# A decoder layer on one core: the softmax exponential written as int16, GpSimd's rounding stage removed, loops written out

## The chip, the core and the metric

The kernel runs on one core of a Trainium2 chip. The metric is the device time of one execution in microseconds. The core's engines work side by side and meet at semaphores: TensorE (PE), VectorE (DVE), ScalarE (ACT), GpSimd (POOL) and SyncE (SP, which issues transfers here). Each takes its instructions strictly in its own order, so an instruction that waits holds all behind it.

## What is computed

A decoder layer on x of shape (4, 512, 512): a self-attention whose values are all quantised (16 heads of 32 columns), a recurrent WKV stage as a second attention, and a gated feed-forward stage, each followed by a residual and a layer norm. The part at issue is the softmax and its quantisation:

```python
def act_quant(x):
    scale = 127.0 / jnp.clip(jnp.max(jnp.abs(x), axis=-1, keepdims=True), EPS)
    q = jnp.clip(jnp.round(x * scale), -128.0, 127.0) / scale
    return x + jax.lax.stop_gradient(q - x)
...
scores = jnp.einsum('bhtd,bhsd->bhts', q, k) * (1.0 / math.sqrt(D))
w = act_quant(jax.nn.softmax(scores, axis=-1))
y = act_quant(jnp.einsum('bhts,bhsd->bhtd', w, v))
y = y.transpose(0, 2, 1, 3).reshape(B, T, C)
y = act_quant(bit_linear(y, Wp))
```

The largest weight of a softmax row is exp(0) over the row's sum, so a quantised weight is round(127 * exp(score - max)), a whole number from 0 to 127, times a factor of the row that can be applied later.

## The kernel before

**Stages.** Each of the four batches b goes through `attention_inputs` (projection and quantisation of q, k, v), `attention`, and `wkv`; the feed-forward stage of batch b-1 is done in slices between the steps of batch b, and that of the last batch at the end. All engines run the same sequence of functions, each its own part. b=0 and b=3 are written out, b=1 and b=2 are two passes of one loop (`Fori(1, B - 1)`) on every engine.

**Attention** handles 64 units of a batch: 4 tiles of 128 rows (t) times 16 heads. A unit is one head on 128 rows against 512 columns. The order is written by hand as slots, one for each unit i, and each engine does in slot i:

- TensorE: the scores of unit i (`score`, L838, one 128x512 product), the turning of unit i-4's weights (`turn`, L855, four 128x128 transposes), and the product of unit i-6's turned weights with v (L860, eight 128x32 products);
- VectorE: the row maximum of unit i (`row_max`, L1134), and the copy of unit i-4's turned weights from PSUM to SBUF (`unturn`, L1141);
- GpSimd: the bias of unit i (`row_bias`, L387: minus maximum times scale), then the rounding of unit i-1 (`unit`, L380);
- ScalarE: the copy of unit i-6's product (`copy_y`, L616), then the exponential of unit i with its row sum (`unit`, L608). The copy waits until unit i-4 is turned and unturned.

**Rounding.** The exponential goes in float32 to `e_row` (two buffers). GpSimd computes e * 127 + 1024 and writes it as float16, where 1024 to 2048 holds whole numbers only: that rounds. TensorE turns these float16 values, and VectorE takes off the 1024 again while it copies. `w_int` has four buffers; the rounding waits on `turned` before it overwrites one. The exponential of unit i waits on `weights_rounded` for unit i-2.

**Projection.** In the slots of tile t, each engine also does steps of the output projection of tiles t-1 and t-2 (`project`): on VectorE some twelve small steps (L1203 to L1247), on ScalarE four, on GpSimd one subtraction (L427, in slot 12), on TensorE transposes and products (L912, L921). The projection of the last tile follows behind the slots.

**Loops.** Tiles 0 and 1 of a batch are written out; tiles 2 and 3 are two passes of an inner loop (`Fori(2, NT)`). Inside loops the semaphore values and some addresses are computed by register instructions. `gx` is reduced over partitions by GpSimd's all-reduce (L348) at a batch's start.

The lines of the exponential, the rounding and the unturning:

```python
a.activation(e_row[:, k % 2, :], score_bank[:, k % 4, :], ACT.Exp, bias=exp_bias[:, k % 4:k % 4 + 1],
             scale=sc[:, at], accum_out=e_sum[:, at]).then_inc(exp_done, 1)
...
g.tensor_scalar(w_int[:, k % 4, :], e_row[:, k % 2, :], QMAX, ROUND16, ALU.mult,
                ALU.add).then_inc(weights_rounded, 1)
...
v.tensor_scalar(wT_int[:, r, :], turn16[:, r, 0:T], -ROUND16, None, ALU.add).then_inc(turned_copied, 1)
```

## Time and profile before

| | us |
|---|---|
| runs, median of 3 | 1040.39 |
| lowest, highest | 1032.44, 1040.66 |
| span of the profiled execution | 1035.0 |
| VectorE busy | 740.0 (71%) |
| TensorE busy (matmul) | 647.6 (63%) |
| ScalarE busy | 560.7 (54%) |
| GpSimd busy | 539.8 (52%) |

The span runs from the first to the last instruction of one profiled execution; the runs are timed apart from it. Busy shares are averages over stages with different limits. A row of the timeline gives the start in us from the span's start, the duration, the engine, the line in the kernel, and the tiles written and read; the brackets behind it give how long the engine was idle before and what released it.

### The profile page before, as it was taken

To read this page: it belongs to the slowest core of one execution; us is meant where nothing else is said; L and a number is where in the kernel's file an instruction comes from. 1 tells how busy PE (TensorE), PEld (TensorE's weight loads), DVE (VectorE), ACT (ScalarE), POOL (GpSimd) and SP (SyncE) were. 2 spreads that over 40 slices of the span, in tenths; PEclk is the share of its full clock that TensorE was granted. 3 is DMA by queue.
4 is the path that set the end of the run, shared out by engine and by line. 5 is a ranking of instruction groups with operands and counts; after the bars stand their busy time and mean duration, and the time that the engine had idled before them with its cause. 6 is when DMAs were issued, how large, how long until landed. Compare 5 with 4: busy or idle time off the path is not lost.

```text
span 1035.0 us, 18358 instructions
## 1 busy us (share of the span) xinstructions
PE 647.6 (63%) x5416; PEld 358.9 (35%) x5416; DVE 740.0 (71%) x1451; ACT 560.7 (54%) x1179; POOL 539.8 (52%) x793
## 2 busy tenths in 40 slices
PE   1336777204776777844576776855477777845887
PEld 0113454102334444412233444423133445423333
DVE  6376987796558897696576887598485987698124
ACT  3166886423578776513378876532368876441330
POOL 5243766463457565644255665465156766474231
PEclk9675987656898889976798877976798977976898
DMA  8800000101000000102000000102000000000001
GB/s 231 190 1 1 2 2 0 41 0 41 1 1 2 2 1 1 41 10 75 1 1 1 2 2 1 39 3 72 10 1 1 3 1 1 1 0 21 21 1 41
DMA packets 11927, 22.42 MB, mean 22 GB/s; under 512 B 1088, under 2 KB 2496, under 8 KB 11840
## 3 DMA queue, kind: packets, MB, share of 16 engines
q1 hardware_dynamic: 7056, 12.86, 3.6%
q0 software_dynamic: 2480, 4.33, 2.4%
q10 hardware_dynamic: 2304, 4.20, 1.1%
q8 instruction: 40, 0.66, 0.3%
q14 instruction: 47, 0.39, 0.1%
HBM read 21.51 MB, written 4.19 MB: 25 GB/s over the span
## 4 chain that ended last, share of the span: by engine, by line
DVE 26%; issue 26%; PE 25%; POOL 13%; ACT 8%; DMA 1%; ACTq 1%; DVEq 1%; POOLq 0%; SPq 0%
PE bank L984 8%; DVE neg_max L1134 5%; PE turn_bank L855 4%; DVE wide L1141 4%; PE bank L921 2%; POOL wide L441 2%; PE turn_bank L860 2%; PE bank L998 2%; POOL arena L445 2%; PE score_bank L838 2%; DVE wide L1113 2%; DVE raw_max L1105 1%; POOL arena L451 1%; POOL wide L380 1%; ACT wide L608 1%
## 5 line engine op out<-in xcount | busy, mean ns | idle before, releaser
L608 ACT ACTIVATE wide<-score_bank,exp_bias,sc 128x512 f32<-128x512 f32 x256 | 199.6, 780 | 42.5 <-POOL exp_bias L387 31.2
L380 POOL TENSOR_SCALAR wide<-wide 128x512 f16<-128x512 f32 x256 | 163.0, 637 | 66.4 <-PE turn_bank L860 23.6
L1134 DVE TENSOR_REDUCE neg_max<-score_bank 128x1 f32<-128x512 f32 x256 | 173.1, 680 | 26.5 <-PE score_bank L838 25.7
L855 PE MATMUL turn_bank<-ident,wide 128*128 128x128 f16 x1024 | 121.7, 253 | 87.6 <-ACT rows L616 80.9
L855 PEld LDWEIGHTS turn_bank<-ident,wide 128*128 128x128 f16 x1024 | 76.8, 112 | 172.4 <-ACT rows L616 90.9
L1141 DVE TENSOR_SCALAR wide<-turn_bank 128x512 f16<-128x512 f16 x256 | 106.7, 417 | 33.9 <-PE turn_bank L860 31.8
L998 PE MATMUL bank<-dT,hT 128*128 128x512 f16 x352 | 84.7, 405 | 47.1 <-DVE o_tile L1376 37.2
L984 PE MATMUL bank<-x2T,gT 128*128 128x512 f16 x352 | 91.4, 407 | 10.3 <-ACT arena L668 4.3
L860 PE MATMUL turn_bank<-v_pair,wide 128*128 128x32 f16 x2048 | 96.5, 182 | 0.0
L493 POOL TENSOR_TENSOR hT<-o_tile,hT 128x512 f16<-128x512 f32 x44 | 51.5, 1171 | 78.2 <-ACT hT L727 78.2
L984 PE MATMUL bank<-x2T,uT 128*128 128x512 f16 x352 | 85.2, 386 | 7.1 <-DVE o_tile L1367 7.1
L860 PEld LDWEIGHTS turn_bank<-v_pair,wide 128*128 128x128 f16 x2048 | 88.1, 103 | 1.9 <-ACT rows L616 0.7
L436 POOL TENSOR_TENSOR rstd<-var_eps,minus_half 128x1 f32<-128x1 f32 x48 | 30.4, 636 | 105.4 <-DVE var_eps L1256 105.4
L387 POOL TENSOR_TENSOR exp_bias<-neg_max,sc 128x1 f32<-128x1 f32 x256 | 50.8, 199 | 61.0 <-DVE neg_max L1134 33.1
L1367 DVE SCALAR_TENSOR_TENSOR o_tile<-bank,us_n,o_tile 128x512 f32<-128x512 f32 x44 | 33.0, 749 | 68.2 <-POOL hT L493 54.7
L838 PE MATMUL score_bank<-kT,qT_even 128*128 128x512 f16 x128 | 58.4, 456 | 22.3 <-ACT wide L608 19.9
L998 PEld LDWEIGHTS bank<-dT,hT 128*128 128x128 f16 x352 | 35.8, 103 | 95.2 <-DVE o_tile L1376 38.7
L616 ACT COPY rows<-turn_bank 128x32 f32<-128x32 f32 (+1 forms) x256 | 46.5, 182 | 38.8 <-DVE wide L1141 36.7
L691 ACT CAST arena<-x_rows 128x512 f16<-128x512 f32 x16 | 9.8, 616 | 98.4 <-DVE x_rows L1262 98.4
L816 PE MATMUL score_bank<-ternT,rows 128*128 128x512 f16 x192 | 53.8, 428 | 12.5 <-DVE wide L1113 8.8
L829 PE MATMUL turn_bank<-ident,rows 128*128 128x128 f16 x64 | 8.2, 268 | 80.5 <-POOL rows L340 75.4
L362 POOL TENSOR_SCALAR arena<-wide 128x1024 f16<-128x1024 f32 x16 | 32.0, 1998 | 50.2 <-ACT wide L587 50.2
(163 smaller groups left out, 1449.7 us busy)
## 6 DMA issues: line engine op xcount, KB each, us to landing
x_in<-x SPq DMA_DIRECT2D x4, 1024.0 KB, 5.3
arena<-wT SPq DMA_DIRECT2D x4, 1024.0 KB, 10.8
vT<-ctxT SPq DMA_DIRECT2D x4, 1024.0 KB, 5.3
out<-o_tile ACTq DMA_DIRECT2D x16, 256.0 KB, 2.0
gT<-gateT POOLq DMA_DIRECT2D x1, 1408.0 KB, 10.4
uT<-upT POOLq DMA_DIRECT2D x1, 1408.0 KB, 19.0
dT<-downT POOLq DMA_DIRECT2D x1, 1408.0 KB, 30.2
ds<-down_s SPq DMA_DIRECT2D x1, 256.0 KB, 13.8
```

The source lines that it names most:

```text
L380: g.tensor_scalar(w_int[:, k % 4, :], e_row[:, k % 2, :], QMAX, ROUND16, ALU.mult, ALU.add).then_inc(weights_rounded, 1)
L387: g.tensor_tensor(exp_bias[:, k % 4:k % 4 + 1], neg_max[:, k % 4:k % 4 + 1], sc[:, bass.ds(unit_index(i), 1)], ALU.mult).then_inc(bias_don ...
L493: g.tensor_tensor(hT[:, k, 1, :], hidden, hT[:, k, 0, :], ALU.subtract).then_inc(hidden_pair_ready, 1)
L608: a.activation(e_row[:, k % 2, :], score_bank[:, k % 4, :], ACT.Exp, bias=exp_bias[:, k % 4:k % 4 + 1], scale=sc[:, at], accum_out=e_sum[: ...
L816: last = te.matmul(score_bank[:, w + t % 2, :], xT[:, t % 2, c * P:(c + 1) * P], ternT[:, w, c, :], start=(c == 0), stop=(c == NC - 1))
L838: te.matmul(score_bank[:, k % 4, :], q[:, bass.ds(pair * T + tile_of(i) * P, P)], kT[:, pair, :], start=True, stop=True).then_inc(scores_d ...
L855: last = te.transpose(turn16[:, r, c * P:(c + 1) * P], w_int[:, k % 4, c * P:(c + 1) * P], ident16[:])
L860: last = te.matmul(turn_bank[:, r, C // 2:C // 2 + HD], wT_int[:, r, c * P:(c + 1) * P], v_pair[:, c, head, half, :], start=(c == 0 and ha ...
L984: last = te.matmul(bank[:], weights[:, g % NC, k * P:(k + 1) * P], x2T[:, g, :], start=(g == 0), stop=(g == 2 * NC - 1))
L998: last = te.matmul((FG, FU)[t % 2][:], hT[:, i, half, t * P:(t + 1) * P], dT[:, i, :], start=(i == 0 and half == 0), stop=(i == NI - 1 and ...
L1134: v.tensor_reduce(neg_max[:, k % 4:k % 4 + 1], score_bank[:, k % 4, :], AX.X, ALU.max, negate=True).then_inc(max_done, 1)
L1141: v.tensor_scalar(wT_int[:, r, :], turn16[:, r, 0:T], -ROUND16, None, ALU.add).then_inc(turned_copied, 1)
```

## The change

GpSimd's rounding (`unit` in its program) and the semaphore `weights_rounded` are gone. The bias gets ln 127 added, in the same GpSimd instruction, which becomes a `tensor_scalar` of two steps. ScalarE writes the exponential, now 127 times as large, straight to `w_int` as int16; it waits on `turned` for the buffer itself. TensorE turns the same bytes, named as float16, and VectorE reads the turned bytes as int16 and converts them to float16 in a copy. The row sum is 127 times as large too, which `VALUE_UNIT` takes up. `e_row` is gone. And all loops, outer and inner, are Python loops, so that every instruction is written out with constants for its waits and addresses.

```diff
-        e_row = wide[:, 0:2, :]
-        w_int = wide[:, 2:4, :].bitcast(F16).rearrange("p a (s c) -> p (a s) c", s=2)
+        w_int = wide[:, 0:2, :].bitcast(I16).rearrange("p a (s c) -> p (a s) c", s=2)
...
+        turn_int = turn_bank[:, :, :].bitcast(I16)
...
-            def unit(b, i):
-                k = ring(i)
-                pool.wait_ge(exp_done, number(b, i) + 1)
-
-                if due(turn_number(b, i) - 3):
-                    pool.wait_ge(turned, turn_number(b, i) - 3)
-                apart(pool, pool_passed)
-                g.tensor_scalar(w_int[:, k % 4, :], e_row[:, k % 2, :], QMAX, ROUND16, ALU.mult,
-                                ALU.add).then_inc(weights_rounded, 1)
...
-                g.tensor_tensor(exp_bias[:, k % 4:k % 4 + 1], neg_max[:, k % 4:k % 4 + 1], sc[:, bass.ds(unit_index(i), 1)],
-                                ALU.mult).then_inc(bias_done, 1)
+                g.tensor_scalar(exp_bias[:, k % 4:k % 4 + 1], neg_max[:, k % 4:k % 4 + 1], sc[:, bass.ds(unit_index(i), 1)],
+                                LOG_QMAX, ALU.mult, ALU.add).then_inc(bias_done, 1)
...
-                with pool.Fori(2, NT) as t:
+                for t in range(2, NT):
...
-            with pool.Fori(1, B - 1) as b:
+            for b in range(1, B - 1):
...
-                if due(number(b, i) - 1):
-                    act.wait_ge(weights_rounded, number(b, i) - 1)
-                a.activation(e_row[:, k % 2, :], score_bank[:, k % 4, :], ACT.Exp, bias=exp_bias[:, k % 4:k % 4 + 1],
+                if due(turn_number(b, i) - 3):
+                    act.wait_ge(turned, turn_number(b, i) - 3)
+                a.activation(w_int[:, k % 4, :], score_bank[:, k % 4, :], ACT.Exp, bias=exp_bias[:, k % 4:k % 4 + 1],
...
-                    pe.wait_ge(weights_rounded, number(b, i) + 1)
+                    pe.wait_ge(exp_done, number(b, i) + 1)
...
-                        last = te.transpose(turn16[:, r, c * P:(c + 1) * P], w_int[:, k % 4, c * P:(c + 1) * P], ident16[:])
+                        last = te.transpose(turn16[:, r, c * P:(c + 1) * P], w_int[:, k % 4, c * P:(c + 1) * P].bitcast(F16), ident16[:])
...
-                in_setup(v.tensor_scalar(s_value[:], w_scale[:, V:V + 1], 1.0 / (KV_RANGE * QMAX), None, ALU.mult))
+                in_setup(v.tensor_scalar(s_value[:], w_scale[:, V:V + 1], VALUE_UNIT / KV_RANGE, None, ALU.mult))
...
-                v.tensor_scalar(wT_int[:, r, :], turn16[:, r, 0:T], -ROUND16, None, ALU.add).then_inc(turned_copied, 1)
+                v.tensor_copy(wT_int[:, r, :], turn_int[:, r, 0:T]).then_inc(turned_copied, 1)
```

The same two loop lines change on every engine (on SyncE the outer one alone).

GpSimd's order at the end of tile 1 and the start of tile 2 of batch 0 (L387 the bias, L380 the rounding, both of `wide` or into `exp_bias`; L427 the projection's subtraction). Before:

```order
L387 TENSOR_TENSOR exp_bias<-neg_max,sc 128x1
L380 TENSOR_SCALAR wide<-wide 128x512
L427 TENSOR_TENSOR arena<-arena 128x512
L387 TENSOR_TENSOR exp_bias<-neg_max,sc 128x1
L380 TENSOR_SCALAR wide<-wide 128x512
...
L400 UNCONDITIONAL_BRANCH
L400 ISA
L387 ISA
L387 TENSOR_TENSOR exp_bias<-neg_max,sc 128x1
L378 REGISTER_ALU
L380 TENSOR_SCALAR wide<-wide 128x512
```

And in the change, with all four subtractions of a batch but the last:

```order
L378 TENSOR_SCALAR exp_bias<-neg_max,sc 128x1 x29
L415 TENSOR_TENSOR arena<-arena 128x512
L378 TENSOR_SCALAR exp_bias<-neg_max,sc 128x1 x16
L415 TENSOR_TENSOR arena<-arena 128x512
L378 TENSOR_SCALAR exp_bias<-neg_max,sc 128x1 x16
L415 TENSOR_TENSOR arena<-arena 128x512
L378 TENSOR_SCALAR exp_bias<-neg_max,sc 128x1 x3
```

The biases stand in one run, with the three subtractions where they were; roundings, branches and register instructions are gone.

VectorE's order in slots 7 and 8 of the looped tiles (L1134 the maximum, L1141 the unturning, the rest the projection's steps). Before:

```order
L1134 TENSOR_REDUCE neg_max<-score_bank 128x1
L1444 REGISTER_ALU
L1212 TENSOR_TENSOR y_real<-y_max,y_scale 128x16
L1141 TENSOR_SCALAR wide<-turn_bank 128x512
L1444 REGISTER_ALU
L1215 TENSOR_SCALAR y_real<-y_real 128x16
L1444 REGISTER_ALU
L1216 TENSOR_REDUCE y_top<-y_real 128x1
L1217 RECIPROCAL y_inv<-y_real 128x16
```

And in the change:

```order
L1122 TENSOR_REDUCE neg_max<-score_bank 128x1
L1200 TENSOR_TENSOR y_real<-y_max,y_scale 128x16
L1129 CAST wide<-turn_bank 128x512
L1203 TENSOR_SCALAR y_real<-y_real 128x16
L1204 TENSOR_REDUCE y_top<-y_real 128x1
L1205 RECIPROCAL y_inv<-y_real 128x16
```

The work stands in the same order; the unturning is a CAST, and the register instructions have gone.

## Rows read from the trace of the kernel before

**Rows 1.** Windows, tiles of b=1: length, busy us of PE, PEld, DVE, ACT, POOL, granted clock.

```profile
313.29:329.81 16.52, 12.60 (x169) 7.52 (x170) 14.16 (x29) 14.62 (x44) 12.17 (x30) 0.85 0.00 1
329.81:351.79 21.98, 15.75 (x218) 10.11 (x218) 20.08 (x46) 18.40 (x52) 15.39 (x35) 0.84 0.01 3
351.79:376.06 24.27, 18.05 (x222) 11.84 (x223) 19.82 (x50) 18.22 (x54) 13.79 (x31) 0.72 0.01 2
376.06:398.25 22.19, 14.52 (x214) 9.70 (x210) 19.30 (x49) 17.41 (x52) 14.38 (x32) 0.92 0.00 0
```

**Rows 2.** Groups of the page: line, engine, operation, tiles, shapes, count, busy us, mean ns, idle.

```profile
L608 ACT ACTIVATE wide<-score_bank,exp_bias,sc 128x512 f32<-128x512 f32 x256 | 199.6, 780 | 42.5 <-POOL exp_bias L387 31.2
...
L380 POOL TENSOR_SCALAR wide<-wide 128x512 f16<-128x512 f32 x256 | 163.0, 637 | 66.4 <-PE turn_bank L860 23.6 <-ACT wide L608 21.3 <-issue 6.6
...
L1134 DVE TENSOR_REDUCE neg_max<-score_bank 128x1 f32<-128x512 f32 x256 | 173.1, 680 | 26.5 <-PE score_bank L838 25.7
...
L1141 DVE TENSOR_SCALAR wide<-turn_bank 128x512 f16<-128x512 f16 x256 | 106.7, 417 | 33.9 <-PE turn_bank L860 31.8 <-PE turn_bank L855 0.8
...
L387 POOL TENSOR_TENSOR exp_bias<-neg_max,sc 128x1 f32<-128x1 f32 x256 | 50.8, 199 | 61.0 <-DVE neg_max L1134 33.1 <-issue 6.8 <-ACT wide L608 5.8
```

**Rows 3.** Timeline, ScalarE, plain part of b=1: start us, us, engine, line, operation, tiles.

```profile
330.79 0.78 ACT L608 ACTIVATE wide<-score_bank,exp_bias,sc 128x512 f32<-128x512 f32 x1
...
331.46 0.19 ACT L608 ACTIVATION_READ_ACCUMULATOR wide<-score_bank,exp_bias,sc 128x1 f32 x1
...
331.87 0.78 ACT L608 ACTIVATE wide<-score_bank,exp_bias,sc 128x512 f32<-128x512 f32 x1
...
332.85 0.78 ACT L608 ACTIVATE wide<-score_bank,exp_bias,sc 128x512 f32<-128x512 f32 x1
```

**Rows 4.** Timeline, GpSimd, the same stretch.

```profile
331.92 0.62 POOL L380 TENSOR_SCALAR wide<-wide 128x512 f16<-128x512 f32 x1
...
332.62 0.19 POOL L387 TENSOR_TENSOR exp_bias<-neg_max,sc 128x1 f32<-128x1 f32 x1
```

**Rows 5.** Timeline, ScalarE, two exponentials with no wait between, b=1 tile 2.

```profile
366.67 0.78 ACT L608 ACTIVATE wide<-score_bank,exp_bias,sc 128x512 f32<-128x512 f32 x1
...
367.60 0.78 ACT L608 ACTIVATE wide<-score_bank,exp_bias,sc 128x512 f32<-128x512 f32 x1
```

**Rows 6.** Timeline, GpSimd, slots 12 and 13 of tile 3 of b=1.

```profile
394.02 1.15 POOL L427 TENSOR_TENSOR arena<-arena 128x512 f16<-128x512 f32 x1
...
395.13 0.19 POOL L387 TENSOR_TENSOR exp_bias<-neg_max,sc 128x1 f32<-128x1 f32 x1
```

**Rows 7.** Timeline, ScalarE, the exponential behind that bias; idle time and its releaser in brackets.

```profile
395.53 0.78 ACT L608 ACTIVATE wide<-score_bank,exp_bias,sc 128x512 f32<-128x512 f32 x1 [1.48 <-POOL exp_bias L387]
```

**Rows 8.** Groups of two projection steps on VectorE: busy us, mean ns.

```profile
L1226 DVE TENSOR_TENSOR arena<-rows,y_quant 128x512 f32<-128x512 f32 x16 | 12.4, 775 | 0.1
...
L1228 DVE TENSOR_SCALAR y_rel<-y_real,y_topinv 128x16 f32<-128x16 f32 x16 | 6.5, 408 | 0.0
```

**Rows 9.** The same two lines by source: count, ns min/median/max, first and last start, shapes.

```profile
L1226 DVE TENSOR_TENSOR arena<-rows,y_quant x16: 681/688/1044, 116.7 to 883.3; 128x512 f32<-128x512 f32 x16
...
L1228 DVE TENSOR_SCALAR y_rel<-y_real,y_topinv x16: 221/409/594, 117.7 to 884.0; 128x16 f32<-128x16 f32 x16
```

**Rows 10.** Timeline, GpSimd, the all-reduce of b=1, 2, 3; idle time before it in brackets.

```profile
253.49 0.38 POOL L348 PARTITION_ALL_REDUCE gx_all<-gx  x1 [6.19 <-issue]
...
493.44 0.38 POOL L348 PARTITION_ALL_REDUCE gx_all<-gx  x1 [10.14 <-issue]
...
733.07 0.38 POOL L348 PARTITION_ALL_REDUCE gx_all<-gx  x1 [7.49 <-issue]
```

**Rows 11.** Timeline, ScalarE, the first exponential of b=1, 2, 3.

```profile
313.29 0.78 ACT L608 ACTIVATE wide<-score_bank,exp_bias,sc 128x512 f32<-128x512 f32 x1
...
554.00 0.78 ACT L608 ACTIVATE wide<-score_bank,exp_bias,sc 128x512 f32<-128x512 f32 x1
...
790.25 0.78 ACT L608 ACTIVATE wide<-score_bank,exp_bias,sc 128x512 f32<-128x512 f32 x1
```

More of the change, by code:

```diff
@@ L1 @@
 from contextlib import ExitStack
-from math import sqrt
+from math import log, sqrt
 import concourse.bass as bass
@@ L8 @@
 F16 = mybir.dt.float16
+I16 = mybir.dt.int16
 ACT = mybir.ActivationFunctionType
@@ L25 @@
 ROUND = 1.5 * 2.0 ** 23
-ROUND16 = 1024.0
+LOG_QMAX = log(QMAX)
+VALUE_UNIT = 1.0
 KV_RANGE = 32.0
@@ L200, in decoder_layer @@
         exp_done = sem("exp_done")
-        weights_rounded = sem("weights_rounded")
         turned = sem("turned")
@@ L302, in _ @@
             sp.dma_start(vT[:], cd[:, 0:NC, :]).then_inc(ctx_loaded, 16)
-            with sp.Fori(1, B) as b:
+            for b in range(1, B):
                 if due(b * NT):
@@ L386, in row_bias @@
                 pool.wait_ge(max_done, number(b, i) + 1)
-                g.tensor_tensor(exp_bias[:, k % 4:k % 4 + 1], neg_max[:, k % 4:k % 4 + 1], sc[:, bass.ds(unit_index(i), 1)],
-                                ALU.mult).then_inc(bias_done, 1)
+                g.tensor_scalar(exp_bias[:, k % 4:k % 4 + 1], neg_max[:, k % 4:k % 4 + 1], sc[:, bass.ds(unit_index(i), 1)],
+                                LOG_QMAX, ALU.mult, ALU.add).then_inc(bias_done, 1)
             def slot(b, i):
                 row_bias(b, i)
-                if not (isinstance(i, int) and i == 0):
-                    unit(b, before(i, 1))
                 project(b, tile_of(i) - 1, ring(i))
@@ L399, in attention @@
                     slot(b, i)
-                with pool.Fori(2, NT) as t:
+                for t in range(2, NT):
                     for i in range(H):
                         slot(b, Unit(t, i))
-                unit(b, UNITS - 1)
                 add_x(b, 0)
@@ L629, in attention @@
                 a.preload_act_table(ACT.Exp)
-                with act.Fori(2, NT) as t:
+                for t in range(2, NT):
                     for i in range(H):
@@ L731, in _ @@
             wkv(0)
-            with act.Fori(1, B - 1) as b:
+            for b in range(1, B - 1):
                 attention_inputs(b)
@@ L877, in attention @@
                     slot(b, i)
-                with pe.Fori(2, NT) as t:
+                for t in range(2, NT):
                     for i in range(H):
@@ L1004, in _ @@
             wkv(0)
-            with pe.Fori(1, B - 1) as b:
+            for b in range(1, B - 1):
                 attention_inputs(b)
@@ L1155, in attention @@
                 before_tiles = chain.passed()
-                with dve.Fori(2, NT) as t:
+                for t in range(2, NT):
                     chain.start(before_tiles + (t - 2) * PROJECT_STEPS)
@@ L1405, in _ @@
             per_batch = first - before_first + 2 * NT
-            with dve.Fori(1, B - 1) as b:
+            for b in range(1, B - 1):
                 chain.start(first + (b - 1) * per_batch)
```

## The prediction

> **What bounds the kernel now.** I read the windows by stage first. One batch in the middle of the run (b=1) spends 85 of its 240 us in the 64 units of attention, and [rows 1] cuts these into its four tiles of 16 units: 16.5, 22.0, 24.3 and 22.2 us. The reader is to see that no engine is full in any of them, that VectorE (DVE) comes nearest (14.2, 20.1, 19.8, 19.3 us busy), and that GpSimd (POOL) is busy for 12 to 15 us of each. So the four engines wait for each other, and the question is along which chain.
>
> The groups of instructions [rows 2] give each unit's work: VectorE 680 + 417 ns, ScalarE 780 ns for the exponential (and its accumulator read and a small copy), GpSimd 637 ns for the rounding and 199 ns for the bias.
>
> The timeline of a plain part of a tile, where VectorE has no projection work, shows the chain [rows 3, 4]. The exponential of one unit starts at 330.79 and its accumulator read ends at 331.46 + 0.19 = 331.65. GpSimd rounds it at 331.92 (0.62), and only then, at 332.62 (0.19), makes the bias of the unit after next, for which ScalarE waits: it starts that exponential at 332.85, 0.04 after the bias. That closes a loop of 332.85 - 330.79 = 2.06 us for two units, 1.03 each, and tile 0 agrees: 16.52 / 16 = 1.03 [rows 1]. The plain pace is set by GpSimd's order of work, not by its busy share. Without that loop ScalarE does a unit in 0.93, from 366.67 to 367.60 [rows 5].
>
> In tiles 1 to 3 VectorE has the projection's small steps to do between units and sets most of the pace. GpSimd appears there in two ways. Once in each of these tiles the 1.15 us subtraction of L427 stands between two biases, behind a rounding, and the exponential after it waits 1.48 us [rows 6, 7]. And VectorE's instructions with two tensors in SBUF, or small ones in SBUF, are stretched when GpSimd is working: L1226 takes 681 ns at best and 775 in the mean, L1228 221 at best and 408 in the mean [rows 8, 9].
>
> **The change part by part.**
>
> *Rounding stage removed (L380, 256 instructions).* The loop exp, round, bias, exp has no round in it. What is late next in a plain part is ScalarE itself and VectorE, both near 0.93 to 0.98 for a unit. I take 0.96, between the bare 0.93 and the 0.98 at which ScalarE already does every second unit in the plain part (332.85 - 331.87) [rows 3]. That is 0.07 a unit. It holds for tile 0 (16 units) and about 7 units of tile 1, before its projection work: 23 x 0.07 = 1.6 us a batch. Bounds: 0.93 gives 2.3, no gain (0.98 and jitter) gives 1.1.
>
> *The L427 stall.* Without a rounding ahead of it, L427 starts one rounding earlier: 0.62 and the 0.08 to the next start, 0.70 of the 1.48. Three tiles of a batch have it inside the attention: 2.1 us. Bounds: all of it, or 0.3, if VectorE would have made the unit late anyway.
>
> *Stretched VectorE instructions.* Mean less best is 94 + 187 = 281 ns a tile [rows 8, 9]; three tiles, 0.8 us a batch, on the path since VectorE sets the pace there. A fourth tile's steps lie behind the attention, where GpSimd did no rounding. Nothing is taken for the others.
>
> Sum of these: 4.5 us a batch, 18 us for four. The new wait on the turning of unit i-4, which the exponential takes over from the rounding, costs nothing: the copy of y ahead of it on ScalarE already waits for the same turning. Were that cover gone (it is, in units 4 and 5 of a batch), the wait is for work begun four units, some 4 us, before.
>
> *Exponential to int16.* 256 instructions of 780 ns keep their count and their PSUM source. No row shows an integer output; the nearest are outputs of the same engine in float, so I take 780.
>
> *The bias as a two-step tensor_scalar.* No such row on one column exists. Below it is a 128x1 operation of 199 ns, above it a tensor_scalar over 512 columns, 637 ns [rows 2]. One column is nearest to the first: 199. With 637 the bias would come 0.44 later; some 0.3 of it lies beside the unturning (0.42) and the copy of y, which the exponential also has to wait for behind the same maximum, and the rest would eat the plain gain.
>
> *Unturning as int16 to f16 copy (L1141, 256 instructions).* It replaces a 417 ns f16 operation on 512 columns from PSUM. The f32 reading of the same 128x512 from PSUM takes 680 ns [rows 2]. So the f16 one runs at nearly two columns a cycle, and the bounds are 417 (int16 is treated like f16) and 680 (it is not). Both sides are two bytes wide, as before, so I take 417. The Trainium skill, VectorE: DVE Perf Modes, section on what auto-detection checks, has two elements a cycle from PSUM wherever every tensor is of a 16-bit type; by it the copy costs what the f16 row shows, and the sum is the same. That rule is shown here for f16 alone, and no row shows it for int16.
>
> *Loops written out.* The outer loop has one backward branch, between b=1 and b=2. The idle time in front of the all-reduce is 6.19 us ahead of b=1, 10.14 behind the branch, and 7.49 ahead of b=3, which is already straight code [rows 10]. Against the mean of the two, 6.84, the branch costs 3.3. The inner loop's branch lies between tiles 2 and 3, and tile 3 is not longer than tile 2 but shorter [rows 1]: nothing for it. Register instructions go too. From the all-reduce to the batch's first exponential, b=1 and b=2, in the loop, take 313.29 - 253.49 = 59.8 and 554.00 - 493.44 = 60.6, and b=3, the same work in straight code, 790.25 - 733.07 = 57.2 [rows 10, 11]. That is 6.0 for the two together; part may be TensorE's clock in that stage, so I take two thirds, 4. Together 7.3; bounds 3 and 10.
> The Trainium skill, Runtime: NRT & Kernel Launch, section on instruction fetch, says that a taken branch to code outside the two pages held makes the engine wait for a fetch. By that rule four inner branches at 3.3 would add 13 us to the gain. The outer branch agrees with it, the tile rows contradict it for the inner one, and the measurement decides.
>
> **Sum.** 18.0 + 7.3 = 25.3 us, so the execution of 1035.0 us would be 1009.7. The runs' median is 1040.4, with 1032.4 at the low end, so the profiled execution is 5.4 below the median; the difference carries over: 1040.4 - 25.3 = 1015.
>
> **The rivals.**
> - *VectorE sets the pace and GpSimd hardly mattered.* For it: VectorE is busy 20.1 of 22.0 us in tile 1 and 19.3 of 22.2 in tile 3. Then only the stretched instructions and a third of the rest come: 0.8 + 1.2 = 2.0 a batch, 8, and 3.3 for the branch: 1040 - 11 = 1029. Against it: the plain part's loop closes to 0.01 us over GpSimd. Chance 0.17.
> - *The gain is larger.* If every tile comes down to VectorE's busy time less the stretch, tiles 1 to 3 take 19.8, 19.5 and 19.0, and tile 0 15.0: 11.7 a batch less. Tile 2's lower granted clock (0.72 against 0.84 and 0.92 in the tiles beside it [rows 1]) stands against all of it; two thirds is 7.8 a batch, 31, and 8 for the loops: 1001. Chance 0.13.
> - *Slower: VectorE reads int16 at one column a cycle.* The unturning is then 680, 0.263 x 256 = 67 us on the engine nearest to being full; the plain gain is gone (1.10 a unit or more) and half of the rest: 1040 + 67 - 12 = 1095. It decides from 417 + 25.3 / 256, some 516 ns. For it: no row of an integer source. Against: width, not type, is what the f16 and f32 rows differ in. Chance 0.08.
> - *Slower through the bias or the exponential* (each over 0.1 us longer a unit): 1045 to 1055. Chance 0.04.
> - *The change does not take the rounding's wait away*, as TensorE now waits for the exponential direct: that wait begins four units behind and has over 2 us to spare. No chance of its own.
>
> **How the numbers follow.** Forecast 0.58, the others as above. Its own range is 1007 to 1025. To hold 8 in 10 the range takes in the neighbours on either side, 1001 and 1029, with the bounds of the unroll: 1000 to 1033. The two slower cases are left out (0.12). A measurement of this kernel tells about 1% (10 us) from no change: faster means below 1030. Forecast and larger gain lie there, 0.71, and half of the small gain, 0.08: 0.79. Within 1%: 0.10. Slower: 0.11.
>
> **What would show it.** In the profile after: tile 0 of a batch at 15.4 us (0.96 a unit) and no idle time of the exponential behind a bias in it; the wait behind L427 near 0.8; L1228 near 221 in the attention; the int16 copy at 417; the gap in front of the all-reduce near 6.8 in all batches; 57 us from there to the first exponential. Wrong would be: the copy over 516 ns, a bias far over 199, or tiles 1 to 3 as long as before though the rounding is gone, which is the first rival.

## The result, and the profile after it

| | before | after |
|---|---|---|
| runs, median of 4 each | 1038.81 us | 994.91 us |
| lowest, highest | 1032.44, 1040.66 | 991.21, 997.98 |
| span of the profiled execution | 1035.0 | 995.7 |
| VectorE, ScalarE, GpSimd busy | 740.0, 560.7, 539.8 | 720.9, 551.0, 397.1 |

The changed kernel takes 0.959 of the time before, with an interval of 0.954 to 0.964. That is 43.9 us less by the medians and 39.3 by the two profiled executions. The forecast was 25.3 less. So the sign was right and the size was not: the time lies below the range, 5 us under its lower end and 20 under the forecast.

From the page of the changed kernel, the busy row, the chain that ended last (shares by engine), and the groups of the unit's instructions:

```profile
PE 642.5 (65%) x5416; PEld 358.4 (36%) x5416; DVE 720.9 (72%) x1451; ACT 551.0 (55%) x1179; POOL 397.1 (40%) x537
...
DVE 33%; PE 23%; issue 20%; POOL 12%; ACT 10%; DMA 1%; SPq 0%; POOLq 0%; ACTq 0%; DVEq 0%
...
L596 ACT ACTIVATE wide<-score_bank,exp_bias,sc 128x512 int16<-128x512 f32 x256 | 200.5, 784 | 13.7 <-POOL exp_bias L378 13.1
L1122 DVE TENSOR_REDUCE neg_max<-score_bank 128x1 f32<-128x512 f32 x256 | 172.6, 678 | 16.8 <-PE score_bank L826 16.1
...
L378 POOL TENSOR_SCALAR exp_bias<-neg_max,sc 128x1 f32<-128x1 f32 x256 | 70.1, 274 | 222.4 <-DVE neg_max L1122 211.9
...
L1129 DVE CAST wide<-turn_bank 128x512 f16<-128x512 int16 x256 | 105.7, 413 | 18.3 <-PE turn_bank L848 18.3
```

Against [rows 2]: the exponential costs the same with an int16 output (784 ns, 780 before), and what it waits for in front fell from 42.5 us to 13.7, of which the bias had 31.2 and has 13.1. The int16 unturning takes 413 ns (417 before). The bias takes 274 ns, not the 199 that the forecast took, but GpSimd now mostly waits for the maximum (211.9 of its 222.4 idle us ahead of the bias), so the longer bias costs little. VectorE's share of the chain is 33%, where it was 26%.

The windows of the four tiles of b=1, columns as in [rows 1]:

```profile
302.60:316.77 14.17, 12.54 (x167) 8.46 (x167) 12.70 (x28) 13.99 (x43) 4.27 (x16) 0.77 0.01 2
316.77:337.19 20.42, 14.66 (x219) 9.34 (x218) 19.28 (x48) 18.31 (x53) 5.77 (x19) 0.92 0.01 2
337.19:358.05 20.86, 15.69 (x222) 10.80 (x223) 18.97 (x50) 17.43 (x54) 5.59 (x17) 0.84 0.00 2
358.05:378.33 20.28, 16.02 (x210) 11.14 (x208) 19.05 (x49) 16.74 (x51) 6.02 (x16) 0.75 0.01 2
```

Every tile is shorter, and ScalarE is busy for 13.99 of the 14.17 us of tile 0: in that tile it is now full. VectorE is busy for 91 to 94% of tiles 1 to 3.

Where the 39.3 us of the two profiled executions went, from the starts of the first and last exponential of each tile and the stages beside them, sums over the four batches:

| stage | before | after | change |
|---|---|---|---|
| attention, 64 units a batch | 338.0 | 303.1 | -34.9 |
| of it tile 0 | 65.9 | 56.7 | -9.2 |
| of it tile 1 | 86.9 | 81.8 | -5.1 |
| of it tile 2 | 93.1 | 83.4 | -9.7 |
| of it tile 3 | 92.2 | 81.2 | -11.0 |
| all-reduce to first exponential | 239.2 | 237.0 | -2.2 |
| idle before an all-reduce (three) | 23.8 | 21.6 | -2.2 |
| all else | 434.0 | 434.0 | 0.0 |

ScalarE's timeline at the start of b=1 (three of its first six units) and in a plain part of tile 0:

```profile
302.60 0.78 ACT L596 ACTIVATE wide<-score_bank,exp_bias,sc 128x512 int16<-128x512 f32 x1 [0.33 <-POOL exp_bias L378]
...
303.37 0.77 ACT L596 ACTIVATE wide<-score_bank,exp_bias,sc 128x512 int16<-128x512 f32 x1
...
304.12 0.77 ACT L596 ACTIVATE wide<-score_bank,exp_bias,sc 128x512 int16<-128x512 f32 x1
...
310.27 0.78 ACT L596 ACTIVATE wide<-score_bank,exp_bias,sc 128x512 int16<-128x512 f32 x1
310.95 0.19 ACT L596 ACTIVATION_READ_ACCUMULATOR wide<-score_bank,exp_bias,sc 128x1 f32 x1
311.11 0.19 ACT L604 COPY rows<-turn_bank 128x32 f32<-128x32 f32 x1
311.20 0.78 ACT L596 ACTIVATE wide<-score_bank,exp_bias,sc 128x512 int16<-128x512 f32 x1
```

The plain pace, from one exponential to the next where VectorE has no projection work, is 311.20 - 310.27 = 0.93, the bare pace of [rows 5], where the forecast took 0.96. And the first six units, which have no copy of y ahead of them yet, go at 304.12 - 303.37 = 0.75. The loop over GpSimd had held them back from the third on. ScalarE at the start of b=1 before:

```profile
315.36 0.78 ACT L608 ACTIVATE wide<-score_bank,exp_bias,sc 128x512 f32<-128x512 f32 x1 [0.44 <-POOL exp_bias L387]
...
317.43 0.78 ACT L608 ACTIVATE wide<-score_bank,exp_bias,sc 128x512 f32<-128x512 f32 x1 [0.22 <-POOL exp_bias L387]
```

These are two units apart, 2.07 us, each behind its bias.

The first units of tiles 2 and 3 had such a wait too. The second exponential of tile 3 of b=1, before and after:

```profile
377.49 0.78 ACT L608 ACTIVATE wide<-score_bank,exp_bias,sc 128x512 f32<-128x512 f32 x1 [0.45 <-POOL exp_bias L387]
```

```profile
358.88 0.84 ACT L596 ACTIVATE wide<-score_bank,exp_bias,sc 128x512 int16<-128x512 f32 x1
```

The tile starts at 376.06 before and at 358.05 after, so this unit comes 1.43 us behind the first one before and 0.83 after. Over the four batches the first six units of tiles 2 and 3 take 72.0 us before and 63.1 after, 9.0 less.

GpSimd and ScalarE around the projection's subtraction (L415, L427 before), tile 2 of b=1:

```profile
353.08 1.16 POOL L415 TENSOR_TENSOR arena<-arena 128x512 f16<-128x512 f32 x1
354.34 0.62 POOL L378 TENSOR_SCALAR exp_bias<-neg_max,sc 128x1 f32<-128x1 f32 x2
```

```profile
354.64 0.78 ACT L596 ACTIVATE wide<-score_bank,exp_bias,sc 128x512 int16<-128x512 f32 x1 [0.46 <-POOL exp_bias L378]
```

The wait behind it is 0.46 us, 1.48 in [rows 7]: 1.02 is gone, where 0.70 was counted. In tile 3, where [rows 7] was read, it is 0.46 too.

The all-reduces of b=1, 2, 3, and the two projection steps of [rows 9] by source:

```profile
244.24 0.38 POOL L349 PARTITION_ALL_REDUCE gx_all<-gx  x1 [6.42 <-issue]
...
472.00 0.38 POOL L349 PARTITION_ALL_REDUCE gx_all<-gx  x1 [7.42 <-issue]
...
701.38 0.38 POOL L349 PARTITION_ALL_REDUCE gx_all<-gx  x1 [7.77 <-issue]
```

```profile
L1216 DVE TENSOR_SCALAR y_rel<-y_real,y_topinv x16: 225/227/228, 114.2 to 843.7; 128x16 f32<-128x16 f32 x16
...
L1214 DVE TENSOR_TENSOR arena<-rows,y_quant x16: 679/680/691, 113.6 to 843.1; 128x512 f32<-128x512 f32 x16
```

The gap at the former outer branch went from 10.14 to 7.42, and the stretch of both projection steps is gone in all 16 places: their slowest takes 228 and 691 ns.

### The profile page after: what moved, and what is told of

It reads as the page before. It is cut to its first block, busy times and chain, and to the rows that moved or that the text cites. A ratio compares the mean times of both kernels' runs of the same rounds, so it can differ in the third digit from the quotient of the medians.

```text
span 995.7 us, 15375 instructions
## 1 busy us (share of the span) xinstructions
PE 642.5 (65%) x5416; PEld 358.4 (36%) x5416; DVE 720.9 (72%) x1451; ACT 551.0 (55%) x1179; POOL 397.1 (40%) x537
## 4 chain that ended last, share of the span: by engine, by line
DVE 33%; PE 23%; issue 20%; POOL 12%; ACT 10%; DMA 1%; SPq 0%; POOLq 0%; ACTq 0%; DVEq 0%
PE bank L972 11%; DVE neg_max L1122 9%; DVE wide L1129 5%; POOL wide L429 2%; PE bank L986 2%; POOL arena L433 2%; ACT wide L596 2%; POOL arena L415 2%; PE score_bank L804 2%; POOL arena L439 2%; DVE wide L1101 2%; PE bank L909 2%; DVE raw_max L1093 2%; DMA arena<-wT 1%; DVE arena L1114 1%
## 5 line engine op out<-in xcount | busy, mean ns | idle before, releaser
L596 ACT ACTIVATE wide<-score_bank,exp_bias,sc 128x512 int16<-128x512 f32 x256 | 200.5, 784 | 13.7 <-POOL exp_bias L378 13.1
L1122 DVE TENSOR_REDUCE neg_max<-score_bank 128x1 f32<-128x512 f32 x256 | 172.6, 678 | 16.8 <-PE score_bank L826 16.1
L843 PE MATMUL turn_bank<-ident,wide 128*128 128x128 f16 x1024 | 118.9, 249 | 65.1 <-ACT rows L604 58.4
L378 POOL TENSOR_SCALAR exp_bias<-neg_max,sc 128x1 f32<-128x1 f32 x256 | 70.1, 274 | 222.4 <-DVE neg_max L1122 211.9
L1129 DVE CAST wide<-turn_bank 128x512 f16<-128x512 int16 x256 | 105.7, 413 | 18.3 <-PE turn_bank L848 18.3
L986 PE MATMUL bank<-dT,hT 128*128 128x512 f16 x352 | 86.7, 412 | 42.0 <-DVE o_tile L1364 32.1
L972 PE MATMUL bank<-x2T,gT 128*128 128x512 f16 x352 | 96.2, 422 | 10.2 <-issue 6.4
L972 PE MATMUL bank<-x2T,uT 128*128 128x512 f16 x352 | 87.3, 393 | 7.4 <-DVE o_tile L1355 7.4
L604 ACT COPY rows<-turn_bank 128x32 f32<-128x32 f32 x256 | 48.0, 188 | 40.0 <-DVE wide L1129 34.8
L826 PE MATMUL score_bank<-kT,qT_even 128*128 128x512 f16 x128 | 56.7, 443 | 20.7 <-ACT wide L596 18.5
L826 PE MATMUL score_bank<-kT,qT_odd 128*128 128x512 f16 x128 | 56.7, 443 | 0.0
L972 PEld LDWEIGHTS bank<-x2T,gT 128*128 128x128 f16 x352 | 36.1, 106 | 54.0 <-issue 19.8
## 6 DMA issues: line engine op xcount, KB each, us to landing
gT<-gateT POOLq DMA_DIRECT2D x1, 1408.0 KB, 10.7
```

The lines of the kernel that those rows point to most:

```text
L378: g.tensor_scalar(exp_bias[:, k % 4:k % 4 + 1], neg_max[:, k % 4:k % 4 + 1], sc[:, bass.ds(unit_index(i), 1)], LOG_QMAX, ALU.mult, ALU.add ...
L596: a.activation(w_int[:, k % 4, :], score_bank[:, k % 4, :], ACT.Exp, bias=exp_bias[:, k % 4:k % 4 + 1], scale=sc[:, at], accum_out=e_sum[: ...
L604: a.copy(y_raw[:, bass.ds(unit_index(i), 1), :].rearrange("p a d -> p (a d)"), turn_bank[:, ring(i) % 2, C // 2:C // 2 + HD]).then_inc(y_c ...
L826: te.matmul(score_bank[:, k % 4, :], q[:, bass.ds(pair * T + tile_of(i) * P, P)], kT[:, pair, :], start=True, stop=True).then_inc(scores_d ...
L843: last = te.transpose(turn16[:, r, c * P:(c + 1) * P], w_int[:, k % 4, c * P:(c + 1) * P].bitcast(F16), ident16[:])
L972: last = te.matmul(bank[:], weights[:, g % NC, k * P:(k + 1) * P], x2T[:, g, :], start=(g == 0), stop=(g == 2 * NC - 1))
```

## The experiments

Twelve kernels besides the changed one, each timed with the kernel before on the same chip. The last column is (1 - ratio) x 1037, so that kernels timed on different chips compare.

| kernel | what it is | median us | ratio to before, interval | less by |
|---|---|---|---|---|
| after | the change | 994.9 | 0.959, 0.954 to 0.964 | 43 |
| unroll_only | before, all loops written out | 1020.1 | 0.983, 0.977 to 0.989 | 18 |
| int16_loops | after, loops back but on GpSimd | 1002.4 | 0.969, 0.963 to 0.975 | 32 |
| w_int_8 | before, eight `w_int` buffers | 1035.4 | 0.999, 0.996 to 1.002 | 1 |
| round_later | before, rounding one slot later | 1021.0 | 0.986, 0.980 to 0.991 | 15 |
| idle_free | after, idle rounding that waits for nothing new | 1020.9 | 0.986, 0.982 to 0.991 | 14 |
| idle_exp | the same, waits for its exponential | 1030.1 | 0.994, 0.991 to 0.997 | 6 |
| idle_exp_turn | the same, and for the turning | 1031.2 | 0.996, 0.994 to 0.998 | 4 |
| idle_pow | idle power on one column | 1012.0 | 0.972, 0.967 to 0.977 | 29 |
| idle_half | idle rounding of 256 columns | 1009.5 | 0.971, 0.967 to 0.975 | 30 |
| no_preload | after, without a table load | 988.9 | 0.955, 0.951 to 0.958 | 47 |
| split_low | after, L415 in halves | 990.2 | 0.952, 0.949 to 0.956 | 50 |
| split_no_preload | both | 985.9 | 0.948, 0.945 to 0.951 | 54 |

**The two halves of the change: unroll_only and int16_loops.** The first has only the loop lines of the diff, on every engine; the second has the int16 path with the loops on all engines but GpSimd:

```diff
-            with pe.Fori(1, B - 1) as b:
+            for b in range(1, B - 1):
```

> The kernel before with all loops written out and nothing else changed. The prediction's term for it: 7.3 us less (3.3 for the outer branch, 4 for the inputs stage of b=1 and b=2). The trace of the changed kernel, read stage by stage, allows less: the gap in front of b=2's all-reduce shrank by 2.7 us, the inputs stages of four batches by 2.2 us in all: 5 us, ratio about 0.995. A rival, that straight code does much of the work by freeing the attention of register instructions, expects 10 us or more and the plain pace of b=1 down from 1.03 us a unit.

> The changed kernel with the loops put back on TensorE, VectorE, ScalarE and SyncE (GpSimd's stay written out). If the two halves of the change simply add up, this gives the whole of the attention's gain, 35 us, and lacks some 4 to 5 us of the rest: about 1000 us, ratio 0.963. If straight code is what lets the attention run at 0.93 us a unit, the attention of b=1 stays above 78 us (75.7 in the changed kernel) and the time is 1005 or more.

The int16 path with GpSimd's loops written out gives 32 us, and writing out the loops of the other engines adds some 10 to it (7.5 by the medians). Writing out the loops alone gives 18, well over the 5 us expected. These do not add up to the 43 of the whole: 7 or 8 us are counted twice. How much of that lies in GpSimd's own loops, which int16_loops has written out already, and how much is a true overlap, no run separates.

Tile 1 of the looped batches shows what the loops cost in the attention: it falls from 21.98 to 21.45 us, which is what it took in straight code before. Tile 0 falls from 16.5 to 16.1, below the 16.4 of straight code before. Among the profile's groups, the idle time that ends in issue ahead of a rounding falls from 6.6 us to 0.5. So register instructions stood in GpSimd's queue between the biases and the roundings, on the chain of the plain pace. The forecast had looked for the loops' cost only between batches and in the inputs. The profiled execution of unroll_only bears out only part of the 18: its span is 1025.8 us, 9.2 under the kernel before, and it is the slowest of its four. Of these 9.2, 7.1 lie in the attention (338.0 to 331.0), 5.5 of them in tile 3; its four tiles 2, each at a granted clock of 0.71, gave nothing (93.1 to 93.7).

**Which wait of the rounding counted: w_int_8 and round_later.** Both start from the kernel before. w_int_8 gives the rounding eight buffers, so that it waits for the turning of seven units back; round_later rounds unit i-2 in slot i, with four `e_row` buffers:

```diff
-                if due(turn_number(b, i) - 3):
-                    pool.wait_ge(turned, turn_number(b, i) - 3)
+                if due(turn_number(b, i) - 7):
+                    pool.wait_ge(turned, turn_number(b, i) - 7)
```

```diff
-                if not (isinstance(i, int) and i == 0):
-                    unit(b, before(i, 1))
+                if not (isinstance(i, int) and i < 2):
+                    unit(b, before(i, 2))
```

> The kernel before with eight buffers of rounded weights in place of four (e_row moved to free columns of arena), so that GpSimd's rounding never has to wait for the turning of an earlier unit. Theory A, formed on the trace: in tiles 2 and 3 the rounding waits for the turning, and the bias behind it in GpSimd's order waits with it; that is what the prediction left out, some 3.4 us a batch: 10 to 14 us less, with tile 0 unchanged at 16.5 us. The prediction's own account (loop of exponential, round and bias alone, and stretched VectorE instructions) expects no change, within 2 us.

> The kernel before, with GpSimd rounding unit i-2 in slot i in place of unit i-1 (four e_row buffers). All roundings are still done, but a bias never stands behind a rounding that waits for the newest exponential, and that for the turning has one slot more. If waiting in GpSimd's queue is the cause (theory A), this gives most of the attention's gain: 25 to 30 us less, plain pace 0.93 to 0.98. If GpSimd's use of SBUF next to VectorE is the cause (theory B), nothing is gained, within 3 us, since GpSimd's busy time stays at 540 us.

The wait for the turning is worth nothing (0.999 with 1 inside the interval), against the 10 to 14 us expected from it. The page of the kernel before names TensorE as the releaser of 23.6 us of idle time in front of the rounding [rows 2], and that name misled. In w_int_8 the rounding waits only for a turning of seven units back, and the line reads nearly the same:

```profile
L380 POOL TENSOR_SCALAR wide<-arena 128x512 f16<-128x512 f32 x256 | 162.4, 634 | 67.5 <-ACT arena L608 26.4 <-PE turn_bank L860 22.7 <-issue 4.8
```

A releaser is inferred from the semaphore that was raised last; in w_int_8 the value that the rounding needs was reached units before, so the name there is a coincidence of times. The wait for the exponential is worth 15 us, half of the 25 to 30 expected. GpSimd's timeline in round_later, plain part:

```profile
320.01 0.62 POOL L380 TENSOR_SCALAR wide<-arena 128x512 f16<-128x512 f32 x1
320.70 0.19 POOL L387 TENSOR_TENSOR exp_bias<-neg_max,sc 128x1 f32<-128x1 f32 x1
320.98 0.62 POOL L380 TENSOR_SCALAR wide<-arena 128x512 f16<-128x512 f32 x1
```

It works without a pause and a unit takes 320.98 - 320.01 = 0.97: 0.62 + 0.19 and two start gaps of 0.08. So GpSimd set the pace in two ways, one behind the other: its waits (and the loop's register instructions) made it 1.03 a unit, and without them its own work makes it 0.97, still over the 0.93 of ScalarE. That is why only half of the gain came.

**Work against wait: idle_free, idle_exp, idle_exp_turn.** The changed kernel with an added GpSimd instruction of the old rounding's form behind each bias; nothing reads its output, so what is computed stays the same. In the first it waits only for an exponential that is long past, in the others for the exponential of its unit, and for the turning too:

```diff
+            def idle_round(b, i):
+                k = ring(i)
+                if due(number(b, i) - 1):
+                    pool.wait_ge(exp_done, number(b, i) - 1)
+                g.tensor_scalar(spare_out[:, k % 4, :], spare_in[:, k % 2, :], QMAX, 1024.0, ALU.mult, ALU.add)
```

> The changed kernel with 256 roundings put back on GpSimd as work without use: of free columns into free columns, one a slot behind the bias, with a wait only on what has long happened. It measures the cost of GpSimd's occupancy and its use of SBUF alone. Theory B (sharing SBUF with VectorE) expects most of the loss here: 20 us or more. Theory A (waiting in the queue) expects the stretched VectorE instructions only, 1 to 2 us a batch, and up to 0.5 us a batch behind the subtraction of slot 12: 4 to 8 us more than the changed kernel.

> As idle_free, but each useless rounding first waits for the exponential of its unit, as the real one did. Nobody reads its output. Theory A expects the plain pace back at 1.01 to 1.03 us a unit, and 8 to 12 us more than idle_free over four batches. Theory B expects the same time as idle_free.

> As idle_exp, and each useless rounding also waits for the turning of the unit three before, as the real one did. If the wait for the turning is the part that the prediction left out, this is 8 to 14 us longer than idle_exp, in tiles 1 to 3; if not, the two agree within 2 us. Either way the sum of all three steps should lead back to about 1030 us, the kernel before less its loops.

The work alone costs 26 us (1020.9 against 994.9), where theory A had 4 to 8 and theory B had 20 or more; the cause is settled by the next two kernels. The wait for the exponential costs 9 more, the wait for the turning 1, which is within its uncertainty. GpSimd and ScalarE in the plain part of idle_free:

```profile
319.64 0.27 POOL L380 TENSOR_SCALAR exp_bias<-neg_max,sc 128x1 f32<-128x1 f32 x1
319.99 0.62 POOL L388 TENSOR_SCALAR arena<-arena 128x512 f16<-128x512 f32 x1
320.68 0.27 POOL L380 TENSOR_SCALAR exp_bias<-neg_max,sc 128x1 f32<-128x1 f32 x1
```

```profile
319.94 0.78 ACT L607 ACTIVATE wide<-score_bank,exp_bias,sc 128x512 int16<-128x512 f32 x1
320.99 0.78 ACT L607 ACTIVATE wide<-score_bank,exp_bias,sc 128x512 int16<-128x512 f32 x1
```

GpSimd's period is 320.68 - 319.64 = 1.04, and the exponentials follow it at 1.05. In idle_exp the plain pace is 1.04 as well, so there the wait is hidden by the work; it costs at the start of a tile (the second exponential of tile 3 of b=1 comes 1.24 us behind the first, 0.83 in idle_free) and behind the subtraction. Here the dearer bias does cost: it is 0.27 where round_later has 0.19, and the period is 1.04 where that has 0.97. So these three kernels overstate the rounding, by up to 0.075 x 256 = 19 us if every unit went by GpSimd. That would account for idle_exp_turn, with 1031, being slower than unroll_only with 1020, which does the same kinds of work; no run shows it by itself. The sum of 36 us for rounding and waits holds with the new bias; with the old one it is the 25 us between unroll_only and the changed kernel.

**Occupancy against traffic: idle_pow and idle_half.** The idle instruction is a power on one column in the first, and the rounding of 256 columns in the second:

```diff
-                g.tensor_scalar(spare_out[:, k % 4, :], spare_in[:, k % 2, :], QMAX, 1024.0, ALU.mult, ALU.add)
+                g.tensor_tensor(spare_out[:, k % 4, 0:2].bitcast(F32), ones[:, 0:1], minus_half[:], ALU.pow)
```

> The changed kernel with an idle GpSimd instruction of about 0.64 us behind each bias, as in the kernel with the free idle rounding, but on one column: one power of 128x1 that nothing reads. It holds GpSimd's queue as long as the idle rounding did (0.62) and moves hardly any data. Queue theory (an instruction on GpSimd costs by its length, because the biases stand in line behind it: 0.64 + 0.27 and two start gaps are 1.05 us a unit, over ScalarE's and VectorE's 0.93): the time is that of the idle rounding, 1015 to 1027, tile 0 of a batch 16.0, a batch's attention about 82.5. Sharing theory (what the idle rounding cost was the contention of its 128x512 reads and writes in SBUF with VectorE): the time stays near the changed kernel's, 993 to 1001, and tile 0 near 14.2. In between: both, in the proportion that the time shows.

> The changed kernel with the idle rounding cut to 128x256, about 0.35 us, behind each bias; nothing reads it. GpSimd's row of a unit is then 0.35 + 0.27 and two start gaps, some 0.76 us, under ScalarE's and VectorE's 0.93. Queue theory (only the part of the occupancy over 0.93 costs): most of the 26 us of the full idle rounding is gone, 996 to 1004, with tile 0 at 14.2 to 14.8; what is left comes from the batch's first units, which run at a pitch of 0.76, and from biases that fall behind the idle instruction. Sharing theory (cost goes with the data moved): half of the loss, 1006 to 1010.

In the plain tile the queue explains it all. GpSimd in idle_pow:

```profile
318.98 0.27 POOL L380 TENSOR_SCALAR exp_bias<-neg_max,sc 128x1 f32<-128x1 f32 x1
319.33 0.55 POOL L388 TENSOR_TENSOR arena<-ones,minus_half 128x1 f32<-128x1 f32 x1
319.96 0.27 POOL L380 TENSOR_SCALAR exp_bias<-neg_max,sc 128x1 f32<-128x1 f32 x1
```

The power is shorter than expected (0.55), the period is 0.98, and tile 0 takes 15.05 us; with the full rounding it takes 16.0, and with the half one, whose period would be 0.84, it takes 13.9, no more than the changed kernel's 14.2. The totals fit neither theory alone. The power costs 17 us, far more than sharing allows it and a little less than the queue was to cost; the half rounding costs 15, within what sharing gave and more than the queue did. The rest lies in tiles 1 to 3, and has three parts. Where the clock is not low, tile 1, 2 and 3 of idle_half take some 0.62 us more each than in the changed kernel (tile 1 of b=1: 21.04 against 20.42). Most of that is the queue again. The half rounding stands ahead of the projection's subtraction and moves it back. The exponential behind the subtraction in tile 1 of b=1:

```profile
335.36 0.78 ACT L607 ACTIVATE wide<-score_bank,exp_bias,sc 128x512 int16<-128x512 f32 x1 [0.94 <-POOL exp_bias L380]
```

It waits 0.94 us where the changed kernel has 0.46: that is 0.48 of the 0.62, and the queue theory had left it out. The other 0.14 comes with the projection's small steps, and is traffic. VectorE's group of the step, in idle_free, idle_half and idle_pow:

```profile
L1227 DVE TENSOR_SCALAR y_rel<-y_real,y_topinv 128x16 f32<-128x16 f32 x16 | 8.0, 498 | 0.0
```

```profile
L1227 DVE TENSOR_SCALAR y_rel<-y_real,y_topinv 128x16 f32<-128x16 f32 x16 | 5.4, 339 | 0.0
```

```profile
L1227 DVE TENSOR_SCALAR y_rel<-y_real,y_topinv 128x16 f32<-128x16 f32 x16 | 3.6, 227 | 0.0
```

498, 339 and 227 ns: the stretch follows the columns that GpSimd moves beside it, and is nothing beside an instruction of about the same length on one column. The Trainium skill, GPSIMD Engine Reference, Specifications, says that GpSimd's SBUF interfaces are shared with VectorE, with contention where VectorE has two SBUF inputs or a 2-port mode; the three rows agree for this step. The step with two tensors in SBUF (L1225) is not stretched in these three kernels (683 or 684 ns).

The third part goes with TensorE's clock. The windows of tile 2 in idle_half, the first six units of b=1 and b=2 and then the other ten of both, and the first six units of tile 3 in the kernel before, b=1 and b=2:

```profile
340.24:347.95 7.71, 5.65 (x84) 3.68 (x84) 6.54 (x18) 6.18 (x20) 3.37 (x10) 1.00 0.00 1
569.39:578.65 9.26, 7.20 (x84) 4.26 (x84) 6.58 (x18) 6.20 (x20) 3.38 (x10) 0.82 0.00 1
347.95:361.71 13.76, 10.23 (x138) 6.88 (x139) 12.60 (x33) 11.24 (x35) 9.26 (x24) 0.75 0.01 2
578.65:592.41 13.76, 10.10 (x138) 6.96 (x139) 12.61 (x33) 11.24 (x35) 9.27 (x24) 0.75 0.00 1
```

```profile
376.06:384.48 8.42, 6.22 (x91) 3.89 (x87) 7.86 (x20) 6.68 (x21) 5.11 (x13) 1.00 0.00 0
615.60:625.67 10.07, 7.71 (x96) 4.59 (x94) 8.06 (x20) 7.02 (x21) 5.12 (x13) 0.84 0.00 0
```

The same work takes 1.55 and 1.65 us longer at the lower clock; TensorE's busy time on it is 1.55 and 1.49 longer, VectorE's nearly the same. The whole tiles take 21.47 and 23.01, 22.19 and 23.84: the difference lies in these six units. The other ten units take 13.76 us at 0.75 in both tiles of idle_half. So a low stretch costs in the first six units of tiles 2 and 3, and in these rows not behind them. The changed kernel has 1.00 in all eight of these places, and its tile 3 takes 20.28 at a mean clock of 0.75 and 20.29 at 0.83. The mean clock of the whole execution is 0.807 in the kernel before and 0.809 in the changed one. What places the low stretches was not tried.

In idle_half three of the twelve projection tiles are long by 1.5: 12 x 0.62 + 3 x 1.5 less the 1.2 of tile 0 is 10.7, the whole difference of its attention to the changed kernel's (313.8 - 303.1). Of it some 5.8 is the queue behind the subtraction, 1.7 traffic and 4.5 goes with the clock. So in this kernel GpSimd's occupancy costs more than its traffic.

**What is left of the stalls: no_preload, split_low, split_no_preload.** The changed kernel still loads ScalarE's table between tiles 1 and 2, though only the exponential and copies are around it:

```profile
334.89 0.81 ACT L596 ACTIVATE wide<-score_bank,exp_bias,sc 128x512 int16<-128x512 f32 x1
...
335.82 1.28 ACT L617 ACT_TABLE_LOAD   x1
...
337.19 0.79 ACT L596 ACTIVATE wide<-score_bank,exp_bias,sc 128x512 int16<-128x512 f32 x1
```

```diff
-                a.preload_act_table(ACT.Exp)
```

```diff
-                if step == 12:
+                parts = {12: (0, C)} if t == NT - 1 else {12: (0, C // 2), 13: (C // 2, C)}
+                if step in parts:
...
-                    g.tensor_tensor(y_pair[:, C:], y_norm, y_pair[:, 0:C], ALU.subtract).then_inc(y_pair_ready, 1)
+                    last = g.tensor_tensor(y_pair[:, C + low:C + high], y_norm[:, low:high], y_pair[:, low:high], ALU.subtract)
```

> The changed kernel without the table load of 1.28 us that stands between tiles 1 and 2 on ScalarE; in straight code the exponential's table is loaded already. The exponential after it starts 2.3 us behind the one before, against 0.83 at the end of tile 2 where no load stands: up to 1.3 us a batch, 4 to 5 us in all, if ScalarE sets the pace there; nothing if VectorE does.

> The changed kernel with the projection's subtraction on GpSimd (y_norm minus its high part, 128x512, 1.15 us, slot 12 of tiles 0 to 2's projection) as two halves, one in slot 12 and one in slot 13, with a bias between them. Theory (biases behind a GpSimd instruction wait by its length): the stall of the exponential behind it, 0.5 to 0.6 us longer than its own work in each of 12 places, falls by half of the subtraction, so up to 6.7 us less: 988 to 993. Rival (VectorE's projection steps make that unit late anyway, and TensorE gets the low part one slot later): no change, 994 to 997. Slower if TensorE's turning of the low part, now one slot later, holds its queue: 997 to 1003.

> Both edits on the changed kernel: the subtraction in halves and no table load between tiles 1 and 2 on ScalarE (that alone gave 988.9). If they add up: 983 to 987. If the split brings nothing: 988 to 990. Candidate for the best version.

Without the load the attention takes 297.3 us instead of 303.1, 1.45 a batch, a little more than the load's 1.28. The median is 6.0 less, and the intervals of the two kernels touch. The stall was not new: the exponential behind the load starts 337.19 - 334.89 = 2.30 us after the one ahead of it, and 351.79 - 349.50 = 2.29 in the kernel before. The halves give less than half of what was hoped by the trace: ScalarE in split_low,

```profile
332.01 0.78 ACT L600 ACTIVATE wide<-score_bank,exp_bias,sc 128x512 int16<-128x512 f32 x1
...
333.00 0.78 ACT L600 ACTIVATE wide<-score_bank,exp_bias,sc 128x512 int16<-128x512 f32 x1
...
334.12 0.78 ACT L600 ACTIVATE wide<-score_bank,exp_bias,sc 128x512 int16<-128x512 f32 x1 [0.15 <-POOL exp_bias L378]
```

has 0.99 and 1.12 where the changed kernel has 1.49 and 0.84. That is 0.22 a tile (20.20 against 20.42, 20.63 against 20.85), 2.7 for all twelve; the median says 4.7, and the intervals of the two kernels touch. Both edits together give 985.9 us, 0.948 (0.945 to 0.951), the best version that was run, 9 us under the changed kernel and clear of its interval.

## Why the prediction was right in its mechanism and wrong in its size

- **The chain over GpSimd: right, shown from both sides.** Loosening it in the kernel before (round_later) gives 15 us, and putting the work and its wait back into the changed kernel, with the dearer bias, costs 35. The rival that VectorE set the pace and GpSimd hardly mattered is out. But "not by its busy share" was too strong: right behind the loop's 1.03 stood GpSimd's own work at 0.97.
- **Where the error lies.** The profiled executions differ by 39.3 us, 14.0 more than the 25.3 counted. Tiles 2 and 3 gave 12.9 more than counted, tile 0 gave 4.7 more, tile 1 gave 0.8 less, and the stages outside the attention gave 2.9 less.
- **The plain pace, "23 x 0.07 = 1.6 us a batch": the smaller step that failed.** Tile 0 alone gave 2.3 us a batch (16.47 to 14.18), where 16 x 0.07 = 1.1 was counted; its first six units gave 6.6 of the 9.2 us of all four batches. The pace is 0.93, the lower bound, not 0.96; and the six units at a batch's start go at 0.75 instead of 1.03. The 0.98 of [rows 3] on which I leaned was a pace within the GpSimd loop, no property of ScalarE.
- **Tiles 2 and 3: the step that failed most.** The sum gave the plain gain to "tile 0 (16 units) and about 7 units of tile 1" alone, so tiles 2 and 3 were counted at 0.97 a batch each, and they gave 2.4 and 2.8. Tile 1 was right: 1.46 counted (0.49 plain, 0.97 for the two other terms), 1.3 measured. Of the 12.9 us more over four batches, 9.0 lie in the first six units of the two tiles, which also waited for GpSimd's bias (0.45 in the row above), and for which nothing was counted. In idle_free, which has the work but not the waits, the first six units of tile 3 of b=1 take 7.98 us, as in the changed kernel, so it was the waits that held these units. Another 3.0 are in the units behind the subtraction. Half of the 9.0, 4.5, is in three tiles of the kernel before that are 1.3 to 1.6 us longer than their siblings, each with a granted clock of 0.82 to 0.84 in its first six units where the other five have 0.96 to 1.00; why the changed kernel has none of these is open. The rival "the gain is larger" named tile 2's clock as what stands against it, when the clock was a part of what could be won.
- **The L427 stall: the term mis-sized.** 1.02 of 1.48 went, 0.70 counted. **The stretch** went entirely, as counted. Both sizes depend on what stands beside the steps: in unroll_only L1226 has a mean of 956 ns and L1228 one of 223, against 775 and 408 in [rows 8].
- **Exponential, int16 copy, and the new wait on the turning: right** (784, 413, and 0.2 us of idle time of the exponential put down to TensorE). By the Trainium skill, VectorE: DVE Perf Modes, section on what auto-detection checks, the int16 copy would cost what the f16 one does; the row agrees.
- **The bias at 199: wrong by 75 ns, at no visible cost here,** since GpSimd is now busy for 4.3 of the 14.2 us of tile 0; idle_free shows that it would cost where GpSimd sets the pace.
- **The loops, 7.3 us:** added to the int16 path (GpSimd's already written out) they gave 7.5 by the medians and some 10 by the ratios, so the number was near, but not for the reasons named. The branch gave 2.7 (10.14 to 7.42; 3.3 counted), the inputs of b=1 and b=2 58.4 and 59.3 instead of 59.8 and 60.6 (2.7 together; 4 counted), and b=3's became 1.5 longer. Something came in the attention, where nothing was counted: 7.1 us in the trace of unroll_only, 1.7 on top of the int16 path (304.8 to 303.1). The two traces of the int16 path differ by 3.4 in all, so part of the gain by the medians is placed nowhere. By the Trainium skill, Runtime: NRT & Kernel Launch, Instruction fetch mechanics, a taken branch out of the held pages stalls an engine for a fetch; the outer gap agrees, and tile 3, 0.5 us shorter when written out alone (22.19 to 21.67), allows at most that for the inner branch.

## What to carry to other kernels

Where a chain through a helping engine closes on the pace of the others, that engine costs by all that stands in its queue (its work, its waits, the start gaps, the loop's register instructions). When a stage leaves it, count the gain down to the next engine's bare pace, and look for it in every place where the waits acted: here the start-up units of a batch (6.6 us) and of tiles 2 and 3 (9.0, half of it with the clock) gave more than the plain part. Take the bare pace from a place where the chain does not act, not from within it. A releaser that the page names with a large sum is a guess until the wait is changed: 23.6 us of it were worth nothing here.

## What the runs showed of the hardware

- A `tensor_scalar` of two steps on one column takes GpSimd 274 ns with a pointer and a constant, against 199 for the product of two tensors of one column; consecutive GpSimd instructions start about 0.08 us after the end of the one before.
- A power on one column takes GpSimd 0.55 us in the plain part, nearly as long as a two-step operation on 512 columns (0.62), and the VectorE step that a rounding of 512 columns stretches to 498 ns keeps its 227 beside it.
- An explicit table load of the table already in use takes its full 1.28 us.
- A stretch of granted clock 0.82 costs 1.55 us against 1.00 over the first six units of a tile (9.26 and 7.71 us in idle_half); the ten units behind them take 13.76 us in both tiles.
